# Slot update of a slot-routed network as two 64-row column halves in 128 partitions, and fewer tile loads before its second pass

**Profile.** The page is one execution under the profiler, slowest core; times in us unless marked ns, Lnnn a source line. Parts: engine busy times, 40 slices in busy tenths (PEclk is TensorE's granted clock), DMA queues, the critical chain, the costliest instruction groups (busy, mean ns, idle before and its releaser), DMA issues.

```text
span 2243.8 us, 43370 instructions; the slowest of 8 cores (2236.7 to 2243.8 us)
## 1 busy us (share of the span) xinstructions
PE 1779.1 (79%) x14810; PEld 988.0 (44%) x14810; DVE 1376.3 (61%) x2321; ACT 1078.1 (48%) x1707; POOL 868.0 (39%) x747
## 2 busy tenths in 40 slices
PE   4979999999887763578888888888888888877756
PEld 2434444444443331344555555455555555534321
DVE  4355656565455643766667776666677766657546
ACT  0057576665733422155655555565555555436410
POOL 2001101110022103376666777666667766632100
PEclk9989999999989976689999999999999999979875
DMA  9414656665469858311112112211211121179399
GB/s 214 74 48 110 143 115 129 135 144 123 114 154 253 255 111 160 104 38 58 54 70 76 58 49 75 76 67 57 76 67 48 67 76 48 52 213 305 81 290 324
DMA packets 90664, 264.25 MB, mean 118 GB/s; under 512 B 14000, under 2 KB 22193, under 8 KB 90068
## 3 DMA queue, kind: packets, MB, share of 16 engines
q1 hardware_dynamic: 51876, 178.98, 25.3%
q0 software_dynamic: 33968, 65.72, 16.8%
q10 hardware_dynamic: 4608, 16.78, 2.1%
HBM read 234.10 MB, written 80.48 MB: 140 GB/s over the span
## 4 chain that ended last, share of the span: by engine, by line
PE 56%; DVE 13%; issue 10%; ACT 9%; POOL 5%; DMA 5%; DVEq 0%; ACTq 0%; SPq 0%; POOLq 0%
PE bF L1965 11%; PE aF L469 6%; PE bF L2079 5%; PE aF L510 5%; PE bF L1975 5%; PE aS L545 3%; PE aO L525 3%; ACT Wslot L569 3%; PE f_F L1052 2%; DMA Wslot<-aWv 2%; PE f_C L1073 2%; POOL xout L1866 2%; ACT b_vt L2207 1%; PE aF L477 1%; POOL htok L2541 1%
## 5 line engine op out<-in xcount | busy, mean ns | idle before, releaser
L569 ACT ACTIVATE Wslot<-aS,cvals_s 128x1024 bf16<-128x1024 f32 (+3 forms) x384 | 327.7, 899 | 173.2 <-PE aS L545 172.4
L1965 PE MATMUL bF<-xout,Wslot 128*128 128x256 bf16 x2048 | 269.9, 292 | 22.7 <-ACT hfeat L2200 8.7
L1866 POOL TENSOR_TENSOR xout<-b_m,b_hf 128x1024 bf16<-128x1024 bf16 x128 | 250.0, 1963 | 64.2 <-DVE b_m L2342 64.0
L1965 PEld LDWEIGHTS bF<-xout,Wslot 128*128 128x128 bf16 x2048 | 204.8, 104 | 82.9 <-issue 47.0
L2342 DVE TENSOR_TENSOR b_m<-bB,b_xx 128x1024 bf16<-128x1024 f32 x128 | 155.4, 1215 | 57.5 <-PE bB L1927 55.5
L545 PE MATMUL aS<-aQf,aKf 64*128 64x512 bf16 (+3 forms) x768 | 134.6, 346 | 24.4 <-ACT Wslot L569 18.1
L525 PE MATMUL aO<-aVaug,Wslot 128*128 128x65 bf16 x2304 | 130.0, 199 | 25.3 <-DVE Wslot L651 24.8
L2200 ACT ACTIVATE hfeat<-bF 128x512 bf16<-128x512 f32 x128 | 76.2, 595 | 151.3 <-PE bF L1965 151.2
L2530 POOL TENSOR_TENSOR b_rk<-hfeat 128x1024 bf16<-128x1024 bf16 x32 | 69.9, 2183 | 192.7 <-ACT hfeat L2200 192.7
L2079 PE MATMUL bF<-Wslot,b_ygT 128*128 128x512 bf16 x512 | 132.8, 406 | 6.9 <-ACT b_vt L2207 5.0
L525 PEld LDWEIGHTS aO<-aVaug,Wslot 128*128 128x128 bf16 x2304 | 91.4, 100 | 83.5 <-issue 72.1
(11 more groups left out here) (332 smaller groups left out, 3842.5 us busy)
## 6 DMA issues: line engine op xcount, KB each, us to landing
xin<-x1d SPq DMA_DIRECT2D x64, 512.0 KB, 5.9
xin<-x3d SPq DMA_DIRECT2D x36, 512.0 KB, 8.8
xin<-x SPq DMA_DIRECT2D x32, 512.0 KB, 6.7
xout<-x SPq DMA_DIRECT2D x32, 512.0 KB, 5.6
x1d<-xout SPq DMA_DIRECT2D x32, 512.0 KB, 4.0
x2d<-xin SPq DMA_DIRECT2D x32, 512.0 KB, 2.7
xin<-x2d SPq DMA_DIRECT2D x32, 512.0 KB, 3.5
x3d<-xin SPq DMA_DIRECT2D x32, 512.0 KB, 4.2
```

The costliest lines, as they stand in the source:

```text
L569: e_ex.inc(a.activation(Pk[:, :, qo:512], psS[i % 2][:, :, 0:512 - qo], AF.Exp, bias=cvals[:, 1:2], scale=0.125), s)
L1866: return eng.tensor_tensor(dst, mm[:].rearrange("p (a o q) -> p a o q", a=2, o=2), hf[n % 2][:, 2 * s:2 * s + 2, :].unsqueeze(1).broadcast_to(
L1965: mm = t.matmul(ps[:, o * 256:(o + 1) * 256], w[:, dc, oc * 128:(oc + 1) * 128], mixb[:, sl, dc, :], start=(dc == 0), stop=(dc == NDC - 1))
```

**Starting point.**

| What | Value |
| --- | --- |
| time, median of 3 runs | 2247.25 us (2245.94 to 2248.48) |
| the profiled execution's own time | 2245.3 us |
| its span on the slowest core (core 2) | 2243.8 us |
| spans of the eight cores | 2236.7 to 2243.8 us |
| PE busy | 1779.1 us (79%) |
| DVE busy | 1376.3 us (61%) |
| ACT busy | 1078.1 us (48%) |
| POOL busy | 868.0 us (39%) |
| mean granted TensorE clock, core 2 | 0.898 |
| PE idle before `GM` matmuls, ended by the DVE additions of `H` (L1310) | 8.8 + 4.2 us |

**Reference program.**

```python
def ffn(x, slot_init, w1, b1, w2, b2, tau, Wih, Whh, bih, bhh,
        wq, bq, wk, bk, wv, bv, ln_g, ln_b, wvp, bvp, wo, bo):
    S = slot_init                                   # 64 slots x 1024
    ctx = concat([x, broadcast(S.mean(0))])
    h = gelu(ctx @ w1 + b1)                         # tokens x 512
    logits = (h @ w2 + b2) / (abs(tau) + 0.1)       # tokens x 64
    alpha = top8_softmax(logits)                    # zero elsewhere
    si = (alpha.T @ x) / (alpha.sum(0) + 1e-8)[:, None]
    gi = si @ Wih.T + bih                           # 64 x 3072: r, z, n
    gh = S @ Whh.T + bhh
    r, z = sigmoid(i_r + h_r), sigmoid(i_z + h_z)
    n = tanh(i_n + r * h_n)
    S = (1 - z) * n + z * S
    q, k, v = S @ wq + bq, S @ wk + bk, S @ wv + bv # 256, 256, 1024 wide
    y = S + softmax(q @ k.T / 16) @ v
    y = layernorm(y) * ln_g + ln_b
    return alpha @ (y @ wvp + bvp) @ wo + bo        # tokens x 1024
x = x + attn_a(ln(x)); x = x + ffn(ln(x)); x = x + attn_b(ln(x)); x = x + ffn(ln(x))
```

**Patch.** Matrices of 64 slots x 1024 columns are held as 128 partitions x 512 columns: columns 0 to 511 in partitions 0 to 63, columns 512 to 1023 in partitions 64 to 127. TensorE writes the two halves to the two halves of a PSUM bank, alternating between them (`rows64`, `SI`, `H`); `alpha` is transposed twice so that `aT` stands in both halves of the partitions. The gates are computed in the order r, n, z, four transposes of 128x128 replace eight of 64x64, and the mean and the mean square of each slot's two halves are added by a small matmul with `sel`. Single-column activations load ScalarE's tables ahead of their use. The `gh` terms are made in three steps instead of six, one block later, with two tiles of `bih` loaded instead of four. In the last network tiles 28 to 31 stay in `xin` for the second pass, tiles 0 to 4 are loaded for it while the first pass runs, and the constants of the update are loaded earlier.

```diff
+def _halves(v):
+    v = np.asarray(v).reshape(-1, 2, 512).transpose(1, 0, 2).reshape(2, 1, -1)
+    return np.ascontiguousarray(np.tile(v, (1, 64, 1)).reshape(128, -1))
...
-    aT = sb("aT", (64, T), BF16)
-    S0b = sb("S0b", (64, 1024), BF16)
+    aT = sb("aT", (128, T), BF16)
+    S0b = sb("S0b", (128, 1024), BF16)
...
-        hs = [h[:].rearrange("p a b -> p (a b)").bitcast(F32)
-              for h in (hfe[0], hfe[1], htok, htok2)]
-        CA = [hs[i][0:64, j * 1024:(j + 1) * 1024] for i in (0, 1) for j in (0, 1)]
-        Cr, Cz, Cn, Hn = CA
-        S0f, T1, T2, Sn = [hs[i][0:64, j * 1024:(j + 1) * 1024]
-                           for i in (2, 3) for j in (0, 1)]
+        hb = [h[:].rearrange("p a b -> p (a b)") for h in (hfe[0], hfe[1], htok)]
+        hs = [[h[:, j * 1024:(j + 1) * 1024].bitcast(F32) for j in range(4)]
+              for h in hb]
+        Cr, Cz, Cn, Hn = hs[0]
+        S0f, lng, lnb, bvc = hs[1]
+        T1, T2, Sn = hs[2][0:3]
+        sib = hb[2][:, 3072:3584]
         w0 = W[0][:].rearrange("p a b -> p (a b)")
         w1a = w0[:, 0:4096].rearrange("p (a o) -> p a o", o=512)
         w1b = w0[:, 4096:8192].rearrange("p (a o) -> p a o", o=512)
         wqk = w1b
-        bvc, boc = [w0[:, 0:4096].bitcast(F32)[0:64, j * 1024:(j + 1) * 1024]
-                    for j in range(2)]
-        lng, lnb = Cr, Cz
-        SVW = S0b
+        boc = w0[:, 0:1024].bitcast(F32)
+        SVW = S0b[:, 0:512]
+        def half(h):
+            return slice(64 * h, 64 * h + 64)
+        def blk_of(dc):
+            return (dc % 4) * 2 + dc // 4
...
                 ("LN", m0),
-                ("H", b, 0), ("LT", n[3]), ("LM", b), ("H", b, 1),
+                ("H", b), ("LT", n[3]), ("LM", b),
...
-                if t[0] == "H" and not (first and 2 <= b <= 4):
+                if t[0] == "H" and not (first and 3 <= b <= 5):
...
-            groups = [range(0, 4), range(4, 8), range(8, 12), range(12, 16),
-                      range(16, 20), range(20, 22), range(22, 26),
-                      range(26, 30), range(30, 31), range(31, 32)]
-            e_y = [ev(f"y{i}", g, 16) for i, g in enumerate(groups)]
+            groups = [range(0, 2), range(2, 3), range(3, 4), range(4, 5),
+                      range(5, 7), range(7, 11), range(11, 15), range(15, 19),
+                      range(19, 21), range(21, 25), range(25, 28)]
+            names = [f"y{i}" for i in range(10)] + ["s2_0"]
+            e_y = [ev(n, g, 16) for n, g in zip(names, groups)]
             grp = {t: i for i, g in enumerate(groups) for t in g}
             fl = [w[:].rearrange("p a b -> p (a b)") for w in (*W[1:4], wv_, wvp_)]
             f4 = [[w[:, 2048 * i:2048 * (i + 1)].bitcast(F32) for i in range(4)]
                   for w in fl]
-            xs = (xt + f4[0] + f4[1] + f4[2]
+            ht2 = htok2[:].rearrange("p a b -> p (a b)")
+            xs = ([xt[6], xt[7], xt[4], xt[5], w0[:, 1024:3072].bitcast(F32)]
+                  + [ht2[:, 2048 * i:2048 * (i + 1)].bitcast(F32) for i in range(2)]
+                  + f4[0] + f4[2] + f4[1]
                   + [w0[:, 4096 + 2048 * i:6144 + 2048 * i].bitcast(F32)
-                     for i in range(2)] + f4[3] + f4[4] + xt[0:2])
-            e_s01 = [ev(f"s2_{i}", [i], 16) for i in range(2)]
-            e_st = ev("st0", range(2, 32), 16)
+                     for i in range(2)] + f4[3] + f4[4][0:3] + xt[0:4])
+            e_st = ev("st0", range(32), 16)
...
                     for tt in range(BT):
-                        mm = t.transpose(psT[i % 2][0:64, tt * 128:(tt + 1) * 128],
-                                         alpha[:, 4 * b + tt, :], identb[:])
+                        for h in range(2):
+                            mm = t.transpose(
+                                psT[i % 2][half(h), tt * 128:(tt + 1) * 128],
+                                alpha[:, 4 * b + tt, :], identb[:])
                     p_["AT"].inc(mm, tok)
...
                     for h in range(2):
-                        t.matmul(psC[0:64, h * 512:(h + 1) * 512], alpha[:, g, :],
+                        t.matmul(psC[half(h), 0:512], alpha[:, g, :],
                                  hts[g % 12][:, h * 512:(h + 1) * 512],
                                  start=(g == 0), stop=(g == 31),
                                  skip_group_check=True)
-                    p_["SI"].inc(t.matmul(psE[0:64, 0:1], alpha[:, g, :],
-                                          onesb[:, 0:1], start=(g == 0),
-                                          stop=(g == 31), skip_group_check=True),
-                                 tok)
+                    for h in range(2):
+                        mm = t.matmul(psE[half(h), 0:1], alpha[:, g, :],
+                                      onesb[:, 0:1], start=(g == 0),
+                                      stop=(g == 31), skip_group_check=True)
+                    p_["SI"].inc(mm, tok)
...
-                    c0 = (j % 2) * 512
+                    ps = psF[i % 2]
                     for dc in range(NDC):
-                        t.matmul(psF[i % 2][0:64, :], sT[:, dc, :],
-                                 Wih[j // 2][:, dc, c0:c0 + 512],
-                                 start=(dc == 0), stop=False)
-                    p_["H"].inc(t.matmul(psF[i % 2][0:64, :], onesb[0:1, 0:64],
-                                         bhb[0:1, j * 512:(j + 1) * 512],
-                                         start=False, stop=True), tok)
+                        for h in range(2):
+                            t.matmul(ps[half(h), :], sT[:, dc, :],
+                                     Wih[j][:, dc, h * 512:(h + 1) * 512],
+                                     start=(dc == 0), stop=False,
+                                     skip_group_check=True)
+                    for h in range(2):
+                        c0 = j * 1024 + h * 512
+                        mm = t.matmul(ps[half(h), :], onesb[0:1, 0:64],
+                                      bhb[0:1, c0:c0 + 512], start=False,
...
+                for c in range(4):
+                    mm = t.transpose(ps[:, c * 128:(c + 1) * 128],
+                                     src[:, c * 128:(c + 1) * 128], identb[:])
+                return mm
+            def rows64(ps, lhs, rhs):
+                for dc in range(NDC):
+                    for h in range(2):
+                        mm = t.matmul(ps[half(h), :], lhs(dc),
+                                      rhs[:, dc, h * 512:(h + 1) * 512],
+                                      start=(dc == 0), stop=(dc == NDC - 1),
+                                      skip_group_check=True)
+                return mm
+            def slots(dc):
+                return sT[:, blk_of(dc), :]
             mvv.wait_ge(t, "si")
-            mp.inc(tr(psT[0], S0b, 64), "siT")
+            mp.inc(tr4(psT[0], sib), "siT")
             mvv.wait_ge(t, "siT")
-            for i in range(6):
-                if i % 2 == 0:
-                    e_wih[i // 2].wait_ge(t, 0)
-                if i >= 2:
-                    mvv.wait_ge(t, ("gi", i - 2))
-                c0 = (i % 2) * 512
-                for dc in range(NDC):
-                    mm = t.matmul(psF[i % 2][0:64, :], sT[:, dc, :],
-                                  Wih[i // 2][:, dc, c0:c0 + 512],
-                                  start=(dc == 0), stop=(dc == NDC - 1))
-                mp.inc(mm, ("gi", i))
+            for i, key in ((0, "gr"), (2, "gn"), (1, "gz")):
+                e_wih[i].wait_ge(t, 0)
+                if key == "gz":
+                    mvv.wait_ge(t, "gr")
+                mp.inc(rows64(psF[i % 2] if i < 2 else psC[:, 512:1024], slots,
+                              Wih[i]), key)
             mvv.wait_ge(t, "Snb")
...
-            for h in range(2):
-                for dc in range(NDC):
-                    mm = t.matmul(psF[h][0:64, :], sT[:, dc, :],
-                                  wv_[:, dc, h * 512:(h + 1) * 512],
-                                  start=(dc == 0), stop=(dc == NDC - 1))
-                mp.inc(mm, f"v{h}")
+            mp.inc(rows64(psF[0], slots, wv_), "v")
             mvv.wait_ge(t, "k")
             for oc in range(2):
                 mm = t.matmul(psL[0:64, 0:64], qk[:, oc, :], qk[:, 2 + oc, :],
                               start=(oc == 0), stop=(oc == 1))
             mp.inc(mm, "qk")
             mvv.wait_ge(t, "atb")
-            mp.inc(t.transpose(psT[0][0:64, 0:64], at[:, 0, :], identb[0:64, 0:64]),
-                   "at")
+            mp.inc(t.transpose(psT[0][:, 0:64],
+                               at[:].rearrange("p a s -> p (a s)"),
+                               identb[0:64, 0:64]), "at")
             mvv.wait_ge(t, "atT")
-            ma.wait_ge(t, "v1")
+            ma.wait_ge(t, "v")
             for h in range(2):
-                mm = t.matmul(psC[0:64, h * 512:(h + 1) * 512], at[:, 1, :],
-                              vb[:, h * 512:(h + 1) * 512], start=True, stop=True)
```

(279 more changed lines are left out.)

63 lines of the change are left out of this document (35 added, 28 removed).

**Effect.** The edit saved 2.3% of the run time.

| | before | after |
| --- | --- | --- |
| time, median | 2247.86 us (2245.94 to 2252.13, 4 runs) | 2196.62 us (2193.31 to 2198.04, 4 runs) |
| ratio, with its 95% interval | | 0.9767 [0.9749, 0.9786] |
| span of the profiled execution, slowest core | 2243.8 us | 2191.8 us |
| PE / DVE / ACT busy | 1779.1 / 1376.3 / 1078.1 us | 1741.2 / 1358.6 / 1075.6 us |
| mean granted TensorE clock, core 2 | 0.898 | 0.898 |

The kernel is 51 us faster, where 38 were forecast.

The account below looks back on a forecast made before the run. The last network was taken as bound by its serial slot-update chain, then by DMA stores. Gains of 23 us there, 10 in the first network's update and 5 from staged-term waits sum to 38: 2209 us, range 2196 to 2229.

Parts of the forecast that it names:

- without any overlap: Both networks' column halves on TensorE: if halves merely don't overlap, 2228 us expected; no separate chance given.
- what the first passes gain: Passes before both slot updates: about 5 us from staged-gate-term waits in the first network, 3 from slot-input matmuls in the last.
- shorter slot-input matmuls: Last network's first pass: with these added to the update's 20 us, the last network gains about 23.
- the waits for staged terms: First network: 13 us of TensorE waits for staged gate terms mostly go, as the reload through DRAM goes; about 5 us.
- the last network's update, 20 us: Last network's serial slot-update chain of 53.2 us: gates save 6, the stretch to the next transposes 6, the remainder about 8.
- The gates: Last network's update: 48 gate matmuls fall from 12.22 to about 6.4 us as column halves overlap; saves 6.
- The VectorE stretch behind them: Last network's update, gate matmuls' end to next transposes: 9.6 us falls to 3.5 at 128x512 with z last; saves 6.
- The rest: Last network's update, remaining 31 us: loses about 8 by halved value and output matmuls, half-length normalization, early table load, less mean exchange.
- DMA limits the first network's gain: First network's update: weight loads fill DMA nearly to its end, next stage's small loads queue behind; 10 of 20 us counted.
- DMA sets the end: Last network's second pass: 16.8 MB of stores take some 47 us; nine tiles (15 us) leave earlier DMA, so loads keep up.

**Why the forecast was right in direction and 13 us short.**

**The main cause.** The largest part of the gain is that matmuls with 64 stationary columns, sent to the two column halves of TensorE, run side by side. With the same matmuls widened to 128 columns, so that none can run beside another (the sums then are not the layer's), the kernel took 0.9866 of the kernel before, and with them side by side 0.9767: 22 of the 51 us. They lie in both first passes (5.9 and 7.4 us), in the stretch of the first network's update (2.4) and in the last network's update (6.1). The forecast had this price nearly right in total: it expected 2228 us without any overlap, 19 more than with it. It was wrong about where this price falls, and most of the 13 us by which the forecast fell short are elsewhere: without side by side the kernel still gained 30 us, where the forecast had 19.

**Step that failed: what the first passes gain.** The forecast took 5 us for the first network's pass, all of it from waits for staged gate terms, and 3 for shorter slot-input matmuls in the last network's. They lost 17.9 and 8.7 us, 26.6 instead of 8. The forecast gave side-by-side matmuls almost wholly to the slot update. In the last network, whose pass stages no gate terms, nearly all of the 8.7 is side by side (7.4, by the widened matmuls) and a table load (1.2, by leaving the early activations out). The pass was taken to be paced by other engines; it isn't throughout. On the mean of the cores its first five blocks of four tiles took 15.5 us where they took 16.1, the last two full ones 12.0 and 7.0 instead of 13.4 and 9.5, and the end, from the last transposes to the first gate matmul, 5.4 instead of 7.4. At the end the slot-input sum is on the chain (a pair of 512-column matmuls 0.45 us instead of 0.90, both at the half clock).

**Step that failed with it: the waits for staged terms.** In the first network TensorE stood 13.0 us behind additions that waited for bias tiles, and the forecast let these mostly go, for 5 us. They didn't: one wait of 13.9 us for the first bias tile is left in the kernel after and holds TensorE for 10.4, so that only 2.6 went. Giving the kernel before six staging buffers, so that no tile is loaded into a buffer still being stored, did gain 6 us (ratio 0.9974 [0.9953, 0.9996]). Of the 17.9 us of the pass, 5.9 are side by side, 6.2 is what the six buffers gained in it, and some 6 weren't isolated. They lie mostly in the four blocks that hold the gate terms: 91.8 us before, 86.3 with six buffers, 82.0 with widened matmuls (which keep three steps for the gate terms instead of six, and these in pairs), 79.5 after. Which part of the new staging gives them is open.

**Step that was too large: the last network's update, 20 us.** It gained 14.5 on the mean of the cores, and 15.1 on core 0, where it falls into three terms as in the forecast. The gates gained 7.1 where 6 were forecast: before, 48 matmuls in about 12.2 us; after, 32 on the chain in 5.15 and z hidden. The VectorE stretch behind them gained 3.5 where 6 were forecast: it went from 9.6 to 6.1 us instead of to 3.5, since seven operations of 0.70 us queue behind the n gate, z's addition among them. The rest gained 4.5 where 8 were forecast, and half of what is missing is the output product, which gained nothing: sixteen matmuls in 3.61 us at a granted clock of 1.00 (2.4 GHz) before, the same sixteen as eight pairs in 3.60 us at 0.50 (1.2 GHz) after. At the lower level a pair costs what two matmuls in a row cost at the upper one. But pairs don't bring the lower level with them: in the kernel without the early table loads the same eight pairs ran at 1.00 and took 1.92 us, on every core. The update was no shorter for it, since the table load of 1.28 us was on its chain. The Trainium skill, page "TensorEngine Tiling (Array Packing)", section "Theoretical Speedup", gives up to twofold for 64 columns; the traces agree where the clock is the same (0.45 us for 0.90 in the slot-input sum, 1.92 for 3.61 in the output product), while between the kernels before and after the output product shows a factor of 1.0, the clock counted in.

**Step that held in part: DMA limits the first network's gain.** The forecast gave the first network 10 of its update's 20 us, because its weight loads fill DMA and the next stage's small loads would queue behind them. The stretch gained 6.9. The update itself fell by 14.3 us, from 53.5 to 39.2, and half of that was lost, as said to DMA, but by another way: not small loads that queue (the first took 8.8 us from issue to landing, against 10.1 before), but GpSimd, which remained in the drain of its barrier for 20.28 us until the last weight load had landed, 7.7 us after VectorE was done.

**Step that held, with its size: DMA sets the end.** The forecast left the second pass nearly as it was and counted on nine tiles fewer to let the loads keep up with a shorter update. With all 32 tiles loaded after the slot-input sum the second pass took 59.0 us, with the change 51.9, before the change 56.1. So without the tile part the shorter update would have made the second pass 3 us longer; with it the pass shortened by 4.2, which the sum had left out.

**What is left.** Out of 51 us, runs give 22 to side by side, about 6 to the reload and 6.5 to the tiles, and 2 to 4 to the tables. The other 13 or so is what is left over, not a measurement, and the gains of single runs needn't add up. It holds the form of 128x512 and the new staging of the gate terms, neither of which was run alone; what speaks for the form is that the kernel with widened matmuls still has an update of 44.8 us against 53.2, with VectorE operations of 0.70 us where they took 1.23.

**What to carry to other kernels.**

A product of 64 rows is worth splitting into two column halves wherever TensorE is on the chain. Read its time together with the granted clock: at the half clock a pair costs what two cost at the full one, and here a kernel with a microsecond or so more ahead of a product ran it at the other level (1.92 us instead of 3.62). So a small experiment can gain in one place what it loses in another. When a chain between two DMA-bound stretches gets shorter, take bytes out of it as well, or the gain reappears as a longer drain or as a barrier that waits for a load. And count such a change in every stage that uses it: here half of the gain was in the two first passes, for which the forecast had 8 of its 38 us.

**What the runs showed of the hardware.**

- Matmuls for the other column half needn't stand next to each other. With a one-column matmul of the left half between two wide ones they still started 0.03 us apart, and with eight of the left half ahead of eight of the right all sixteen took 2.78 us at the full clock, where sixteen to one half had taken 3.61 in the kernel before. The Trainium skill, page "TensorEngine Tiling (Array Packing)", section "Key Properties", says that different tiles can load weights and multiply in parallel; the traces agree, and show that turning the order doesn't switch this off. Of the forms tried, only filling the array (128 columns) did.
- The same sixteen matmuls of the output product took 3.62 us as eight pairs at a granted clock of 0.50, 1.92 us as the same eight pairs at 1.00 in the kernel without early table loads, and 2.78 us partly overlapped at 1.00, each on all eight cores. What decides the level wasn't isolated; the pairing alone doesn't.
- The drain of a barrier on GpSimd ended 0.7 us after the last of the 2 MB loads that GpSimd had issued was in, in both kernels (841.1 after 840.4, 864.1 after 863.4), although its last computation was 20 and 12 us earlier.
- A table load cost 1.28 us on the chain and lengthened the last full block of each pass by 1.3 us (7.0 to 8.3), no more. The Trainium skill, page "ScalarE: Activation LUTs", section "What ACT_TABLE_LOAD costs", gives 1283 ns for the load, which the rows match, and a further 1380 ns of drain, of which the block shows nothing.
